# Cached keys through a DRAM scratch and VectorE's block transpose, with the K/V projection split in two

## The diff under test

The pages of all batch rows are first copied, all groups at once, into a scratch in DRAM, `kv_rows`, by GpSimd's queue: 128 transfers of 32 rows of 8 KB (33.5 MB read, as much written), of which 16 are issued for each two counts of `s_up`, that is for each of L0's column blocks finished on TensorE. From there a step loads its values in one transfer, and its keys in four transfers with runs of 32 elements (128 bytes), laid so that VectorE's `transpose`, which turns each 32x32 block by itself, gives the transposed keys. That transpose stands on VectorE between `masked(1)` and `masked(2)`, and the four transposes on TensorE are gone. The keys' `lo` part moves from VectorE to GpSimd, behind the probabilities and ahead of `rotate`. On TensorE the first two chunks of the next K/V projection stand between the scores of heads 1 and 2, the other two behind head 3, ahead of the Q projection. ScalarE handles the K/V part and the cached values ahead of the squares of Q, and `rotate` waits for these squares (`s_sq`).

```diff
+        kv_rows = nc.dram_tensor("kv_rows", (B, L, G, 2 * D), F32, kind="Internal").ap()
 # SyncE
             def load_kv(g, b, u, n=None):
-                sp.load(page_regs, pages[0:1, bass.ds(b * NPP, NPP)])
+                rows = kv_rows[one(b), :, one(g), :].rearrange("o k g n -> (o k) (g n)")
                 if n is not None:
                     sp.wait_ge(s_kt, n - 1)
+                for j in range(D // PAGE):
+                    sp.dma_start(k_in[u][cut(j, PAGE)].rearrange("a (i n) -> a i n", n=PAGE),
+                                 rows[:, cut(j, PAGE)].rearrange("(i a) n -> a i n", a=PAGE)).then_inc(s_kd[u], 16)
+                if n is not None:
                     sp.wait_ge(s_vl, n - 1)
-                for j in range(NPP):
-                    page = sp.snap(page_regs[j], min_val=0, max_val=PAGES - 1)
-                    sp.dma_start(kv_in[u][cut(j % PPC, PAGE), j // PPC, :],
-                                 ap["kv"][one(page), :, one(g), :].rearrange("o k g n -> (o k) (g n)"),
-                                 ).then_inc(s_kvd[u], 16)
+                sp.dma_start(v_in[u][:], rows[:, D:].rearrange("(c p) n -> p c n", p=P)).then_inc(s_vd[u], 16)
 # GpSimd
+            gp.wait_ge(s_small, 16 * SMALL)
+            for b in range(B):
+                gp.wait_ge(s_up, 2 * b + 2)
+                gp.load(page_regs, pages[0:1, cut(b, NPP)])
+                for j in range(NPP):
+                    page = gp.snap(page_regs[j], min_val=0, max_val=PAGES - 1)
+                    gp.dma_start(kv_rows[b, cut(j, PAGE)].rearrange("k g n -> k (g n)"),
+                                 ap["kv"][one(page)].rearrange("o k g n -> (o k) (g n)")).then_inc(s_page[b >= 2], 16)
...
             def rotate(n, u):
...
-                gp.wait_ge(s_vh, n + 1)
+                gp.wait_ge(s_sq, n + 1)
...
+            def keys(n):
+                gp.wait_ge(s_kth, n + 1)
+                gp.tensor_tensor(kTl[:, 0:L], kT_raw[:], f32(kTh[:, 0:L]), ALU.subtract).then_inc(s_ktl, 1)
...                                        # step, behind the four products with row_inv
+                keys(n)
                 rotate(n, 1 - u)
 # ScalarE
             def project(n, u):
+                act.wait_ge(s_kv, n + 1)
...
+                act.activation(junk[:, QH, :], ps[:, 5, 0:D], ACT.Square, accum_out=sumsq[:, QH:QH + 1])
+                copy(v[u][0][:, KC - 1, :], ps[:, 5, D:2 * D])
+                values(n, u)
                 act.wait_ge(s_q, n + 1)
                 for h in range(QH):
                     ins = act.activation(junk[:, h, :], ps[:, 4, cut(h)], ACT.Square, accum_out=sumsq[:, h:h + 1])
                 ins.then_inc(s_sq, 1)
 # VectorE
-            def keys(n):
-                dve.wait_ge(s_kth, n + 1)
-                lo(kTl[:, 0:L], ps[:, 7, :], kTh[:, 0:L]).then_inc(s_ktl, 1)
+            def keys(n, u):
+                dve.wait_ge(s_kd[u], (n // 2 + 1) * (16 * (D // PAGE)))
...
+                dve.transpose(kT_raw[:], k_in[u][:]).then_inc(s_kt, 1)
...
                 masked(1)
+                if not last:
+                    keys(n, 1 - u)
                 masked(2)
...
-                    keys(n)
+                    rope_k(n, shifted(b, 1), 1 - u)
                     rope_q(n, shifted(b, 1))
-                    rope_k(n, shifted(b, 1), 1 - u)
 # TensorE
                     if h == 2 and not last:
-                        pe.wait_ge(s_acc, n)
-                        turn_keys(n, 1 - u)
+                        project_kv(n, g, is_row(b, B - 1), (0, 1))
...
-                    project(n, g, is_row(b, B - 1))
+                    project_kv(n, g, is_row(b, B - 1), (2, 3))
+                    project_q(n)
```

More of the change, by code:

```diff
@@ L146, in cond_resid_kernel @@
         wo_in = at("wo_in", 192512, [P, QH, H], F32)
-        kv_in = [at("kv_in0", 200704, [P, KC - 1, 2 * D], F32), at("kv_in1", 204800, [P, KC - 1, 2 * D], F32)]
+        v_in = [at("v_in0", 200704, [P, KC - 1, D], F32), at("v_in1", 202752, [P, KC - 1, D], F32)]
+        k_in = [at("k_in0", 204800, [P, L], F32), at("k_in1", 206848, [P, L], F32)]
+        kT_raw = at("kT_raw", 64000, [P, L], F32)
         junk = at("junk", 208896, [P, QH + 1, D], F32)
@@ L210, in cond_resid_kernel @@
         s_wol, s_wop = sem("wo_lo"), sem("wo_lo_by_pool")
-        s_kvd = [sem("kv_loaded0"), sem("kv_loaded1")]
+        s_page = [sem("first_pages_gathered"), sem("other_pages_gathered")]
+        s_kd = [sem("k_loaded0"), sem("k_loaded1")]
+        s_vd = [sem("v_loaded0"), sem("v_loaded1")]
         s_xsh, s_xsl = sem("xs_hi"), sem("xs_lo")
@@ L216, in cond_resid_kernel @@
         s_kab, s_ks, s_kr = sem("k_rope_terms"), sem("k_rope_sum"), sem("k_rotated")
-        s_kt, s_kth, s_ktl = sem("kT_cached"), sem("kT_hi_ready"), sem("kT_lo_ready")
+        s_kt, s_kth, s_ktl = sem("k_blocks_turned"), sem("kT_hi_ready"), sem("kT_lo_ready")
         s_knt, s_knh, s_knl = sem("kT_new"), sem("kT_new_hi"), sem("kT_new_lo")
@@ L225, in cond_resid_kernel @@
         s_pn = sem("prob_ready")
-        s_ptt = [sem(f"pT_ready{c}") for c in range(KC)]
+        s_ptt = sem("pT_ready")
         s_pth = [sem(f"pT_hi_ready{c}") for c in range(KC)]
-        s_ptl = [sem(f"pT_lo_ready{c}") for c in range(KC)]
+        s_ptl = sem("pT_lo_ready")
         s_pv, s_oth, s_otl = sem("attended"), sem("oT_hi_ready"), sem("oT_lo_ready")
@@ L391, in load_wo @@
                 sp.dma_start(wo_in[:], ap["wo"][one(g)].rearrange("o p h n -> (o p) h n")).then_inc(s_wod, 16)
-            page_regs = [sp.alloc_register(f"page{j}") for j in range(NPP)]
             def load_kv(g, b, u, n=None):
-                sp.load(page_regs, pages[0:1, bass.ds(b * NPP, NPP)])
+                rows = kv_rows[one(b), :, one(g), :].rearrange("o k g n -> (o k) (g n)")
                 if n is not None:
                     sp.wait_ge(s_kt, n - 1)
+                for j in range(D // PAGE):
+                    sp.dma_start(k_in[u][cut(j, PAGE)].rearrange("a (i n) -> a i n", n=PAGE),
+                                 rows[:, cut(j, PAGE)].rearrange("(i a) n -> a i n", a=PAGE)).then_inc(s_kd[u], 16)
+                if n is not None:
                     sp.wait_ge(s_vl, n - 1)
-                for j in range(NPP):
-                    page = sp.snap(page_regs[j], min_val=0, max_val=PAGES - 1)
-                    sp.dma_start(kv_in[u][cut(j % PPC, PAGE), j // PPC, :],
-                                 ap["kv"][one(page), :, one(g), :].rearrange("o k g n -> (o k) (g n)"),
-                                 ).then_inc(s_kvd[u], 16)
+                sp.dma_start(v_in[u][:], rows[:, D:].rearrange("(c p) n -> p c n", p=P)).then_inc(s_vd[u], 16)
             load_wq(0)
             load_wo(0)
-            sp.wait_ge(s_small, 16 * SMALL)
+            sp.wait_ge(s_page[0], 2 * NPP * 16)
             load_kv(0, 0, 0)
@@ L416, in group @@
                     load_wq(g + 1)
+                sp.wait_ge(s_page[1], (B - 2) * NPP * 16)
                 with sp.Fori(1, B // 2) as p:
@@ L486, in _ @@
             gp.memset(neg_half[:], -0.5).then_inc(s_const, 1)
+            page_regs = [gp.alloc_register(f"page{j}") for j in range(NPP)]
+            gp.wait_ge(s_small, 16 * SMALL)
[6 more added lines that the diff above has]
+                                 ap["kv"][one(page)].rearrange("o k g n -> (o k) (g n)")).then_inc(s_page[b >= 2], 16)
             gp.wait_ge(s_res, 2 * C)
@@ L518, in rotate @@
                 gp.tensor_tensor(q_rot[:], q_a[:], q_b[:], ALU.add).then_inc(s_qr, 1)
-                gp.tensor_tensor(v[u][1][:, 0:KC - 1, :], kv_in[u][:, :, D:], f32(v[u][0][:, 0:KC - 1, :]),
+                gp.tensor_tensor(v[u][1][:, 0:KC - 1, :], v_in[u][:], f32(v[u][0][:, 0:KC - 1, :]),
                                  ALU.subtract).then_inc(s_vl, 1)
+            def keys(n):
+                gp.wait_ge(s_kth, n + 1)
+                gp.tensor_tensor(kTl[:, 0:L], kT_raw[:], f32(kTh[:, 0:L]), ALU.subtract).then_inc(s_ktl, 1)
             def split_wq(g):
@@ L534, in _ @@
             rotate(0, 0)
+            keys(0)
             xs_lo(1, 1)
@@ L698, in keys, with project @@
                 act.wait_ge(s_kt, n + 1)
-                copy(kTh[:, 0:L], ps[:, 7, :]).then_inc(s_kth, 1)
+                copy(kTh[:, 0:L], kT_raw[:]).then_inc(s_kth, 1)
             def values(n, u):
-                act.wait_ge(s_kvd[u], (n // 2 + 1) * (16 * NPP))
-                copy(v[u][0][:, 0:KC - 1, :], kv_in[u][:, :, D:])
-            def project(n, u, with_values=False):
+                act.wait_ge(s_vd[u], (n // 2 + 1) * 16)
+                copy(v[u][0][:, 0:KC - 1, :], v_in[u][:]).then_inc(s_vh, 1)
+            def project(n, u):
+                act.wait_ge(s_kv, n + 1)
+                if not is_step(n, 0):
+                    act.wait_ge(s_sq, n)
+                    act.wait_ge(s_ms, n)
+                act.activation(junk[:, QH, :], ps[:, 5, 0:D], ACT.Square, accum_out=sumsq[:, QH:QH + 1])
```

(44 more changed lines are left out.)

## What the kernel has to compute

```python
x = x + L0(x)            # gated MLP with a LoRA adapter per batch row
x = x + L1(x)            # linear layer with gated LoRA experts
x = x + L2(x)            # attention over a paged cache: the change acts here
x = x + L3(x)            # one of 16 weight matrices per batch row

# L2: B=8 batch rows, S=128 queries, 8 K/V heads (groups) of 4 query heads each, D=128
q, k, v = x @ Wq.T, x @ Wk.T, x @ Wv.T
q, k = rope(rmsnorm(q)), rope(rmsnorm(k))
kc = k_cache[block_table].reshape(B, 512, 8, 128)     # 16 pages of 32 tokens for each batch row
vc = v_cache[block_table].reshape(B, 512, 8, 128)
k_all, v_all = concat(kc, k), concat(vc, v)           # 640 keys
scores = where(valid, q @ k_all.T * SCALE, -1e30)
out = softmax(scores) @ v_all @ Wo.T
```

## The kernel as it stood

| | value |
|---|---|
| time, median of 3 | 1426.88 us |
| the profiled execution's own time, its span | 1426.95 us, 1425.2 us |
| TensorE busy | 1401.5 us, 98% of the span |
| VectorE, ScalarE, GpSimd busy | 72%, 59%, 45% |
| chain of work that ended last | TensorE 88%, VectorE 6% |
| mean granted clock | 0.995 of full |
| step that starts at 910.01 us, next one | 927.14 us |
| K/V projection, 12 matmuls, start to the start of what follows | 916.78 to 918.21 us |
| a 128x512 subtraction on GpSimd (`v_lo`), mean | 1293 ns |
| DMA engines busy, 320 to 1400 us | 16% |
| L0's gate and up weights: one load of 512 KB, issue to landing | 3.4 us, one in about 12 us |
| data moved by DMA in the first 300 us | 21.68 MB, 72 GB/s |

### Profiler output for the unedited kernel

One profiled execution on the slowest core, in us unless ns is written; L12 is line 12 of the kernel. 1 busy time (PEld: TensorE's weight loads), 2 busy tenths in 40 slices (PEclk: granted clock), 3 DMA queues, 4 the chain that ended last, 5 costly groups with the idle time before them and its releaser, 6 DMA issues.

```text
span 1425.2 us, 27967 instructions
## 1 busy us (share of the span) xinstructions
PE 1401.5 (98%) x8000; PEld 1224.9 (86%) x8000; DVE 1031.9 (72%) x2306; ACT 846.4 (59%) x2138; POOL 639.4 (45%) x700
## 2 busy tenths in 40 slices
PE   7999999999999999999999999999999999999998
PEld 6888877788988888899888888888888888889887
DVE  4544423987788778877887788778777877787777
ACT  3644211565676667666765676667566666666654
POOL 0000004465455455555555555456545555555542
PEclk9999999999999999999999999999999999999999
DMA  8011302111121113111311121113111311111225
GB/s 184 30 44 44 120 21 94 59 28 33 32 106 30 32 32 104 30 29 29 103 29 29 29 103 30 31 32 104 31 32 32 104 30 31 41 48 31 69 79 177
DMA packets 62330, 81.25 MB, mean 57 GB/s; under 512 B 18517, under 2 KB 54998, under 8 KB 59094
## 3 DMA queue, kind: packets, MB, share of 16 engines
q1 hardware_dynamic: 62294, 80.80, 18.5%
HBM read 78.64 MB, written 2.10 MB: 57 GB/s over the span
## 4 chain that ended last, share of the span: by engine, by line
PE 88%; DVE 6%; issue 2%; ACT 2%; SPq 1%; DMA 1%; POOL 0%; DVEq 0%; POOLq 0%; ACTq 0%
PE ps L1163 25%; PE ps L1164 24%; PE ps L1165 24%; PE ps L1413 10%; PE ps L1351 2%; PE ps L1331 1%; DVE wq_lo L810 1%; DVE prob L1088 1%; DMA b_in<-in_b_up 1%; PE ps L1180 1%; DVE w_lo L810 1%; PE ps L1355 0%; ACT b_up L572 0%; ACT wq_hi L572 0%; PE ps L1257 0%
## 5 line engine op out<-in xcount | busy, mean ns | idle before, releaser
L551 POOL TENSOR_SCALAR prob<-prob,row_inv 128x640 f32<-128x640 f32 x256 | 211.9, 840 | 261.9 <-DVE row_inv L1096 257.4
L1088 DVE CUSTOM_DVE_ANT_0 prob<-ps,row_mask,neg_scale 128x640 f32<-128x640 f32 x256 | 222.8, 881 | 144.0 <-PE ps L1165 144.0
L766 ACT ACTIVATE prob<-prob,neg_max 128x640 f32<-128x640 f32 x256 | 212.6, 831 | 115.5 <-DVE neg_max L1088 115.5
L810 DVE TENSOR_TENSOR pT_lo<-ps,pT_hi 128x512 fp32r<-128x512 f32 x320 | 206.8, 678 | 2.5 <-ACT pT_hi L572 2.5
L572 ACT ACTIVATE pT_hi<-ps 128x512 fp32r<-128x512 f32 x320 | 170.4, 602 | 32.5 <-PE ps L1413 32.5
L1163 PE MATMUL ps<-kT_hi,qT_hi 128*128 128x320 f32 x512 | 165.3, 323 | 8.5 <-DVE neg_max L1088 6.5
L1163 PE MATMUL ps<-wq_hi,xs_hi 128*128 128x512 f32 (+1 forms) x512 | 173.3, 338 | 0.1
L1164 PE MATMUL ps<-wq_lo,xs_hi 128*128 128x512 f32 (+1 forms) x512 | 172.8, 338 | 0.0
L1165 PE MATMUL ps<-wq_hi,xs_lo 128*128 128x512 f32 (+1 forms) x512 | 172.0, 336 | 0.0
L1413 PE MATMUL ps<-ident,prob 128*128 128x128 f32 x1280 | 161.2, 273 | 1.8 <-POOL prob L551 1.8
L1165 PE MATMUL ps<-kT_hi,qT_lo 128*128 128x320 f32 x512 | 159.1, 311 | 0.0
(11 more groups left out here) (227 smaller groups left out, 3357.7 us busy)
## 6 DMA issues: line engine op xcount, KB each, us to landing
kv_in<-in_kv SPq DMA_DIRECT2D x1024, 32.0 KB, 1.8
wq_in<-in_wq SPq DMA_DIRECT2D x8, 1536.0 KB, 7.5
w_in<-in_w SPq DMA_DIRECT2D x9, 1024.0 KB, 6.0
wo_in<-in_wo SPq DMA_DIRECT2D x8, 1024.0 KB, 4.9
w_up_in<-in_w_up SPq DMA_DIRECT2D x10, 512.0 KB, 3.4
w_dn_in<-in_w_dn SPq DMA_DIRECT2D x4, 704.0 KB, 4.0
out_y<-y SPq DMA_DIRECT2D x8, 256.0 KB, 4.3
xT<-in_xT SPq DMA_DIRECT2D x3, 512.0 KB, 5.9
```

Source lines behind the costliest of these rows:

```text
L551: gp.tensor_scalar(prob[:, h, :], prob[:, h, :], row_inv[:, h:h + 1], 1.0, ALU.mult, ALU.mult).then_inc(s_pn, 1)
L766: act.activation(prob[:, h, :], prob[:, h, :], ACT.Exp, bias=neg_max[:, h:h + 1], scale=-1.0, accum_out=row_sum[:, h:h + 1]).then_inc(s_e, 1)
L810: return dve.tensor_tensor(out, in_, f32(hi), ALU.subtract)
L1088: dve.tensor_tensor_reduce(out=prob[:, h, :].rearrange("p (k n) -> p k n", k=2), in0=ps[:, bank:bank + 2, 0:KHALF], in1=row_mask[u][:].rea ...
```

## Expected

TensorE bounded the attention before; GpSimd's chain would become longest and cancel the 32 us saved. Inner steps add 3 us, give or take 9, and L0's copies 2: 1432 us, range 1412 to 1452, slower at 0.54.

## Measured

The edit cost 1.4% of the run time.

The kernel takes 1446.35 us after the change (median of four runs, 1444.62 to 1449.21), against 1427.08 before (four runs). The ratio is 1.0136 with a 95% interval of 1.0116 to 1.0156: 19.3 us slower.

The account below looks back on a forecast made before the run.

Parts of the forecast that it names:

- The 32 us that the removed key transposes should free on TensorE: Attention steps on TensorE: taking four key transposes away saves 0.51 us a step, 32 us over 63 steps, not expected to be kept.
- the start of head 2's masking 0.20 us later: Inner step: half K/V projection costs 0.71 us between heads 1 and 2 against the transposes' 0.51, so masking starts 0.20 later.
- the query transposes at the same place as before: Inner step on TensorE: query transposes wait until about 922.75 us, where they stood at 922.71 before.
- the step at 17.18 us: Inner step: stays near 17.18 us against 17.13; 0.51 us saved is all waited for again; +3 us over 63 steps.
- The sum of GpSimd's chain: Inner step: products end near 918.10 us, subtraction takes 1.25 to 1.29, meansq starts near 919.38, q_rot ends near 922.57.
- TensorE ready for the query transposes: Inner step: TensorE is ready at 922.20 us and waits for GpSimd's q_rot until about 922.75.
- GpSimd becomes the longest chain: Inner step: GpSimd's chain replaces TensorE's work as the limit, so TensorE is not expected to keep the 0.51 us.
- the backlog: L0: page copies ask for 4.2 MB read and as much written every 12 us while weights load; 2 us put on it.
- held up threefold: L0: upper case of the copies' cost, up to 20 us where weight loads are held up threefold.
- slack of 6 us: L0: a weight load of 3.4 us has some 6 us of slack before TensorE would wait.
- The premise that this is over anything the engines had moved: L0: the copies' demand exceeds what the DMA engines moved in any stretch, 311 GB/s at most.
- 63 equal steps: Attention: the per-step saving and the waiting are multiplied over 63 steps, giving 32 us saved and +3 us net.

## Afterwards

### Why the prediction was right on the inner step's length and short in L0, at the group's end and at the program's end

The forecast was 1432 us, slower, with 1412 to 1452 as its range; the change measured 1446.35 against 1427.08, slower by 19.3 us. The direction holds, and the size was 14 us short.

**The main cause.** Two new costs make up nearly all of the loss, and GpSimd's longer chain hides the gain. Without the copies of the pages through the scratch the changed kernel takes 10.0 us less (1436.31), of which about 7.1 lie in L0, where TensorE waits for weights, and 2.9 at the end of the program; with the old order of the projection only in the seven steps that end a group it takes 7.9 us less (1438.49). Together that is 17.9 of the 19.3 us. The 32 us that the removed key transposes should free on TensorE, 0.51 us a step, never showed, because TensorE waits for GpSimd in each step, about 0.2 us for the probabilities and 0.3 us for the rotated queries `q_rot`.

**The inner step: right on the chain and the length, with one wait overlooked.** The prediction put the start of head 2's masking 0.20 us later, the query transposes at the same place as before, and the step at 17.18 us. Measured: 0.21 us later (3.66 against 3.45 us into the step), 12.70 us into the step in both kernels, and 17.18 to 17.27 us. The sum of GpSimd's chain, probability products, 1.27 us of subtraction and 3.2 us from `meansq` to `q_rot`, was read from the trace of the kernel before and held to within 0.1 us. Taking 0.98 us out of the chain, by a subtraction in place of the power that makes the norms' scale, removed the wait for `q_rot` and 21.9 us. The overlooked wait is the one for the probabilities. The prediction had TensorE ready for the query transposes 12.19 us into the step, 0.51 us early; it was ready at 12.39, as it came 0.50 us earlier to the probabilities' transposes while their products ended 0.21 us later, at 8.11 us. The step's length does not show this, since `q_rot` ends later still.

**A detail beside it: half right.** The prediction said that GpSimd becomes the longest chain. That is so, by 0.23 us only. With the subtraction moved behind the rotation the kernel took 13.8 us less and not the 24 to 32 expected of it, as ScalarE's squares of Q, which the change puts behind K/V, stood right behind; and about 0.2 us a step stay lost at the probabilities. The prediction also priced the inserted K/V half only by its 0.20 us of delay, and that delay is real: with all of K/V behind head 3 GpSimd's chain starts 0.20 us earlier. It did not see that head 2's scores wait for head 0's masking: with all of K/V behind head 3 the kernel took 16.9 us more.

**L0: the mechanism right, the term mis-sized.** The prediction saw the backlog and put 2 us on it, up to 20 if loads were held up threefold. They were: a load of the gate and up weights took 10.5 us instead of 3.4, and the term measured about 7.1 us (the part of L0 up to the product with `a_down` ends at 161.4 us on average in five kernels with copies, at 154.3 in three without). Its slack of 6 us for a load is what TensorE alone would have had; ScalarE and VectorE must still split the weights after they land (1.06 and 1.23 us). But 3.4 + 6 is under 10.5 in any case, so even with that slack TensorE had to wait. What failed is the choice of 2 us as the likely size: the copies asked for 4.2 MB every 12 us, and once they ran the engines' share was 0.91 to 1.00. The premise that this is over anything the engines had moved holds for long stretches only: from 235 to 240 us the kernel before moved 373 GB/s.

**The end of the program: not seen.** The prediction has no term for it. Every kernel whose GpSimd issued the copies ends 3.3 us after its last store has landed instead of 0.4, behind a drain of GpSimd of 11.9 us: 2.9 us more. Why the drain is long stays open.

**The step that ends a group: not seen.** The prediction counted 63 equal steps. Seven of them project with new weights, whose last `lo` part VectorE makes behind the maskings; by pulling K/V ahead of Q the change needs it 1.7 us too early. The step went from 17.74 to 19.05 us, seven times 1.3; with the old order in these seven steps alone it took 18.01 us.

**Where luck came in.** Two costs that the prediction has no term for, 9 us at the groups' ends and 2.9 at the program's end, fit under its upper bound of 1452 because L0 took 7.1 us and not the 20 that this bound allowed. Some 3 us also came back where the prediction had nothing: the very first step got 2.05 us shorter and the second step of each group 0.14.

### What to carry to other kernels

Where one engine is busy all the time, take work off it only together with a sum of the chain that takes the work over, up to the point where the busy engine needs its result; here 0.51 us off TensorE became 0.2 us of waiting for GpSimd's probabilities and 0.3 us for its rotated queries. Sum it at every place where the two engines meet, and not only at the last. When matmuls are reordered, go through the steps that differ from the rest, such as the one that switches weights, and ask what each operand waits for in its new place. A background copy that fills the DMA engines is not free because its own deadline is far away: price it by the loads that share the engines with it. Look at the end of the program too when an engine issues transfers for the first time.

### What the runs showed of the hardware that was not expected

VectorE's small sum `k_sum`, two inputs in SBUF, 128x128, takes 278 ns on average in the steps before the change and 958 ns after it, where GpSimd's subtraction `kT_lo` runs beside it; with that subtraction moved behind the rotation it takes 282 ns again. The three groups, before, after and moved:

```profile
L1036 DVE TENSOR_TENSOR k_sum<-k_a,k_b 128x128 f32<-128x128 f32 x61 | 17.0, 278 | 0.0
```

```profile
L1056 DVE TENSOR_TENSOR k_sum<-k_a,k_b 128x128 f32<-128x128 f32 x62 | 59.4, 958 | 0.0
```

```profile
L1056 DVE TENSOR_TENSOR k_sum<-k_a,k_b 128x128 f32<-128x128 f32 x60 | 16.9, 282 | 0.0
```

In the step shown above, GpSimd's subtraction runs from 932.74 to 934.01 us and `k_sum` from 933.34 to 934.16: it ends 0.15 us after the other. The Trainium skill (SBUF — State Buffer, "Who interferes with whom") says that a VectorE instruction with two SBUF inputs contends with a GpSimd instruction that reads SBUF; these rows agree. With the power left out `k_sum` is still slow (948 ns on average), and VectorE's rotation terms stand behind it; `q_rot` waited 0.56 us for them, but TensorE did not wait for `q_rot` there.

A GpSimd that had issued DMA transfers had a closing drain of 11.9 us, counted from the start of its last instruction, where one that had issued none had 1.4 us (five kernels against three). Here 2.9 us of it stood out behind all other work, though the last of these transfers had landed more than 1200 us earlier.

VectorE's transpose of a 128x512 float32 tile in 32x32 blocks took 0.705 us on average, about as long as its other operations of that size. The 33.56 MB of copies from DRAM to DRAM, in rows of 8 KB and counted once, moved together with 4.8 MB of loads in the 125 us from 40 to 165 us, 307 GB/s, at a mean share of the DMA engines of 0.93.
